# Interleaving chunks with moving weights and chunks with stationary weights on TensorE

**Profiler page.** How to read it: one execution, slowest core, us unless ns; L and a number is a source line. 1 busy time by engine, 2 the same in 40 slices (tenths; PEclk the granted TensorE clock), 3 DMA queues, 4 the chain that set the end, 5 groups by cost and what they waited for, 6 DMA issues and landing times.

```text
span 136.7 us, 2211 instructions
## 1 busy us (share of the span) xinstructions
PE 131.6 (96%) x878; PEld 105.4 (77%) x878; DVE 96.6 (71%) x159; ACT 75.2 (55%) x117; POOL 21.6 (16%) x43
## 2 busy tenths in 40 slices
PE   6799999999999999999999999999999999999992
PEld 2389899796896888997998977676675786658881
DVE  0574258719895597748498568898897997989561
ACT  0340180742964204256973367979892898975600
POOL 7102999000000000000008400000000070000000
DMA  3999999999999999888999999999996000000012
GB/s 117 420 278 420 434 417 427 422 422 422 422 415 417 422 422 422 324 307 331 385 298 381 419 386 422 417 300 340 355 328 266 14 5 0 0 0 0 5 31 85
DMA packets 6541, 39.97 MB, mean 292 GB/s; under 512 B 1210, under 2 KB 1402, under 8 KB 1924
## 3 DMA queue, kind: packets, MB, share of 16 engines
q1 hardware_dynamic: 5664, 38.54, 71.7%
q10 hardware_dynamic: 868, 1.31, 3.3%
HBM read 39.45 MB, written 0.39 MB: 291 GB/s over the span
## 4 chain that ended last, share of the span: by engine, by line
PE 91%; DMA 2%; DVE 2%; issue 2%; ACT 1%
PE acc L782 32%; PE acc L805 8%; PE acc L808 8%; PE acc L807 8%; PE stat L805 6%; PE stat L808 6%; PE stat L807 6%; DMA q<-xT 2%; PE aux L851 2%; PE aux L805 1%; PE aux L808 1%; PE aux L807 1%; PE acc L827 1%; PE aux L896 1%; PE aux L929 1%
## 5 line engine op out<-in xcount | busy, mean ns | idle before, releaser
L614 DVE TENSOR_TENSOR w_lo<-ring,w_hi 128x2048 fp32r<-128x2048 f32 x16 | 36.6, 2294 | 4.9 <-ACT w_hi L365 4.9
L365 ACT CAST w_hi<-ring 128x2048 fp32r<-128x2048 f32 x16 | 29.9, 1901 | 0.0
L620 DVE TENSOR_TENSOR w_lo<-ring,w_hi 128x1024 fp32r<-128x1024 f32 x16 | 18.8, 1219 | 1.4 <-ACT w_hi L374 1.3
L805 PE MATMUL acc<-w_hi,a_hi 128*96 128x512 f32 x40 | 16.2, 405 | 0.0
L782 PEld LDWEIGHTS acc<-xc,ring 128*128 128x128 f32 x128 | 15.3, 199 | 0.8 <-issue 0.7
L808 PE MATMUL acc<-w_hi,a_lo 128*96 128x512 f32 x40 | 15.8, 394 | 0.0
L807 PE MATMUL acc<-w_lo,a_hi 128*96 128x512 f32 x40 | 15.7, 393 | 0.0
L782 PE MATMUL acc<-xc,ring 128*128 128x96 f32 x128 | 15.4, 282 | 0.0
L782 PEld LDWEIGHTS acc<-q,ring 128*128 128x128 f32 x128 | 14.8, 192 | 0.2
L782 PEld LDWEIGHTS acc<-k,ring 128*128 128x128 f32 x128 | 14.8, 192 | 0.2
L782 PE MATMUL acc<-k,ring 128*128 128x96 f32 x128 | 14.9, 275 | 0.0
(11 more groups left out here) (166 smaller groups left out, 196.7 us busy)
## 6 DMA issues: line engine op xcount, KB each, us to landing
ring<-weights SPq DMA_DIRECT2D x36, 1024.0 KB, 10.0
q<-xT SPq DMA_DIRECT2D x1, 384.0 KB, 3.3
x_all<-x ACTq DMA_DIRECT2D x1, 384.0 KB, 5.5
hid_all<-bo ACTq DMA_DIRECT2D x1, 384.0 KB, 8.0
b_all<-b ACTq DMA_DIRECT2D x1, 384.0 KB, 9.1
out<-v2n SPq DMA_DIRECT2D x1, 192.0 KB, 2.1
out<-v2n SPq DMA_DIRECT2D x2, 96.0 KB, 1.7
cols_sb<-cols ACTq DMA_DIRECT2D x1, 56.0 KB, 3.5
```

The lines of the kernel that those rows point to most:

```text
L365: act.copy(w_hi[:, parts_of(c)], ring[:, c % RING]).then_inc(hi_done, 1)
L614: dve.tensor_tensor(w_lo[:, parts_of(c)], ring[:, c % RING], w_hi[:, parts_of(c)].bitcast(F32), ALU.subtract).then_inc(lo_done, 1)
L620: dve.tensor_tensor(w_lo[:, parts_of(c), part], ring[:, c % RING, part], w_hi[:, parts_of(c), part].bitcast(F32), ALU.subtract).then_inc(m ...
L805: nc.tensor.matmul(out_, hi[:, kt], w_hi[:, parts_of(c), i, first:end], start=(m != W2 and kg == 0 and i == 0), stop=False)
```

**Starting point.**

| what | value |
|---|---|
| median of 3 runs (lowest, highest) | 137.19 us (137.18, 137.29) |
| span of the profiled execution | 136.7 us |
| PE busy | 131.6 us (96%), 878 instructions |
| PEld busy | 105.4 us (77%) |
| DVE busy | 96.6 us (71%) |
| ACT busy | 75.2 us (55%) |
| DMA | 39.97 MB, mean 292 GB/s |

**Computes.**

```python
h = layernorm(x)
q = h @ wq.T + bq; k = h @ wk.T + bk; v = h @ wv.T + bv            # 1024 x 1024 each
q2 = heads(q @ wiq.T + biq); k2 = heads(k @ wik.T + bik); v2 = heads(v @ wiv.T + biv)
scores = einsum('hnd,hmd->hnm', q2, k2) / 8 + mask(edges)          # 16 heads, 96 x 96
x = x + (softmax(scores) @ v2) @ wo.T + bo
# then x = x + MoE(layernorm(x)): 8 experts, two of them weighted by a router
```

**Patch.** A new function `paired(cx, cs, ...)` issues the 12 products of a moving chunk cx and the first 12 of the 16 matmuls of a stationary chunk cs by turns, then the four that are left. It takes the place of a split_chunk and a stationary_chunk for (4, 5), (7, 8), (12, 13), (15, 16) and (18, 19). The transposes that stood between 7 and 8 now follow both. The orders of ScalarE, VectorE and the transfers are as before.

```diff
+            def paired(cx, cs, rhs, ready):
+                m, kg, h = chunk_of(cx)
+                first_lo = early_lo if cx in EARLY else lo_done
+                pe.wait_ge(first_lo, (EARLY if cx in EARLY else SPLIT).index(cx) + 1)
+                out_ = nat_bank[m, h][0:N, :]
+                w = ring[:, cs % RING].rearrange("p a b -> p (a b)").rearrange("p (t k j) -> p t k j", t=PER, k=KT)
+                def whole(step):
+                    t, kt = step // KT, step % KT
+                    if step == 0:
+                        landed(pe, cs)
+                        pe.wait_ge(evac, WHOLE.index(cs) - ACC + 1)
+                    if t == 0:
+                        ready(kt)
+                    return nc.tensor.matmul(acc_of(cs)[:, N * t:N * (t + 1)], w[:, t, kt], rhs[:, kt],
+                                            start=(kt == 0), stop=(kt == KT - 1))
+                for i in range(KG):
+                    kt = KG * kg + i
+                    if cx in EARLY and i == PER:
+                        pe.wait_ge(lo_done, SPLIT.index(cx) + 1)
+                    nc.tensor.matmul(out_, g_hi[:, kt], w_hi[:, parts_of(cx), i, :], start=(kg == 0 and i == 0),
+                                     stop=False)
+                    whole(3 * i)
+                    nc.tensor.matmul(out_, g_hi[:, kt], w_lo[:, parts_of(cx), i, :], start=False, stop=False)
+                    whole(3 * i + 1)
+                    last = nc.tensor.matmul(out_, g_lo[:, kt], w_hi[:, parts_of(cx), i, :], start=False,
+                                            stop=(kg == 1 and i == KG - 1))
+                    if i == KG - 1:
+                        last.then_inc(chunk_done, 1)
+                    whole(3 * i + 2)
+                for step in range(3 * KG, PER * KT):
+                    last = whole(step)
+                last.then_inc(chunk_done, 1)
...
-            split_chunk(4, g_hi, g_lo)
 
             def ready_q(kt):
-                if kt == 0:
-                    pe.wait_ge(evac, 4)
+                if kt % PER == 0:
+                    pe.wait_ge(evac, kt // PER + 1)
...
-            stationary_chunk(5, q, ready_q)
+            paired(4, 5, q, ready_q)
             split_chunk(6, g_hi, g_lo)
-            split_chunk(7, g_hi, g_lo)
+            paired(7, 8, q, nothing)
             pe.wait_ge(k_nat, 1)
             pe.wait_ge(keys_out, 3)
             natural_transposed(aux[0], nat, 0).then_inc(kT_done, 1)
-            stationary_chunk(8, q, nothing)
...
-            split_chunk(12, g_hi, g_lo)
-            stationary_chunk(13, k, nothing)
+            paired(12, 13, k, nothing)
...
-            split_chunk(15, g_hi, g_lo)
-            stationary_chunk(16, q, nothing)
+            paired(15, 16, q, nothing)
             stationary_chunk(17, k, nothing)
-            split_chunk(18, g_hi, g_lo)
-            stationary_chunk(19, k, nothing)
+            paired(18, 19, k, nothing)
```

**Predicted.** TensorE was taken to bound the kernel from 22 to 80 us; 137.2 - 1.2 (hidden loads) + 0.9 + 1.3 (stalls at the scores) = 138.2 us, range 136.7 to 139.2, slower by over 0.2% given 0.70.

**Effect.** Change in run time: +0.87%.

| | before | after |
|---|---|---|
| median of 20 runs each | 137.28 us | 139.25 us |
| lowest to highest | 137.0 to 139.42 us | 137.42 to 139.56 us |
| ratio, 95% interval | | 1.0087 [1.0046, 1.0127] |
| span of the profiled execution | 136.7 us | 135.9 us (its own time 137.61 us) |

What follows compares the result with a forecast made beforehand.

Steps and rivals of the forecast that it cites:

- The step on the gain: TensorE in the five pairs: one weight load hidden per stationary product following a moving one, 60 x 0.02 = 1.2 us saved.
- The step on the first wait: First scores, after chunk 12's later end: additions ready at 60.9, TensorE there at 60.05, a stall of 0.9 us.
- The step on the second wait: Second scores, after chunk 18's later end: additions ready at 81.7, TensorE there at 80.4, a stall of 1.3 us.
- The step on what follows: From 80 us on: ScalarE, about a microsecond later, gets that back in its idle gaps; no further loss counted.
- The strongest way to the other side: At the 60 places: 0.05 to 0.06 us saved each, 3.3 us against 2.2 of stalls, 136.1 us; faster given 0.23.

**Why the prediction was mostly right, and where its sizes were off.**

**The main cause of the slower kernel** is that issuing a chunk with moving weights and one with stationary weights by turns delays the end of the moving chunk, and ScalarE stands in program order waiting for just that end before it rounds the next chunk. Chunk 12 ended 2.8 us after its start when it ran alone, and 5.0 us after it when interleaved with 13. ScalarE's evacuation, its rounding of chunk 15 (1.9 us) and VectorE's low part of it (2.3 us) all follow that end, and only behind them in VectorE's order stand the additions that the scores need. TensorE waited 0.8 us at the first scores and 1.0 us at the second. With the rounding moved ahead of the evacuation in ScalarE's order, twice, the waits were gone and the stretch from the first product of chunk 4, where the two kernels begin to differ, to the end of the traced execution fell from 113.0 to 110.9 us (112.4 before the change). The same two moves in the kernel before changed nothing (112.5). With only the two pairs that feed such a chain interleaved the stretch was 114.0, with only the other three 111.5.

**The measured size of the loss.** Within one execution the change costs 0.5 to 0.6 us of that stretch, and twice the same (113.0 us in both traces of the changed kernel). The forecast was +1.0 us, the measured ratio 1.0087 is +1.2 us, and the medians of the 20 runs lie 2.0 apart. What goes beyond 0.6 isn't shown to be the change's. Taken group by group, the lower times have medians of 137.18 before and 137.74 after, the upper ones 139.08 and 139.28; the medians of all 20 lie further apart because 14 of the 20 of the changed kernel are upper ones and 8 of the 20 before, and a second session with the unaltered changed kernel had 4 upper ones of 12 and a ratio of 1.0032 [0.9983, 1.0082]. So the direction of the forecast held and its size was about twice the change's own. That 138.2 us lies near the 138.5 us which the ratio gives is in part luck, and the plain median of 139.25 us lies just above the range, which ended at 139.2.

**The step on the gain: right mechanism, undersized.** The forecast took 0.02 us for a load hidden, by giving 0.09 of a chunk's 3.54 us to its first pass, and 1.2 us for 60 places. (With its 0.111 us for the other 31 passes 0.10 is left; the plain difference from the chunk of 3.57 us, 0.03, was nearer.) A moving product and a stationary matmul took 0.454 us one after the other and 0.426 by turns, so a place saves 0.028 us. There are 56 new places and not 60, for in four of the five pairs the stationary chunk had followed the moving one before, and its first pass came cheap already. That makes 1.6 us, and with both waits away the kernel gained 112.4 - 110.9 = 1.5 us. With turns of two products and two stationary matmuls, which have 26 new places, it gained 0.6. The pass takes 0.111 us behind another pass and 0.083 behind a 512-column product. The page "TensorE: Matmul & The Clock Gate" of the Trainium skill, section "LDWEIGHTS (loading the stationary operand)", gives columns / 1.2 ns for a load, which by estimate is 107 ns for 128 columns. The 0.111 us a pass lies near it, but the four transposes of 96 x 128 values ahead of chunk 14, whose loads are of 128 columns too, take only 0.33 us together, 0.083 each, so that figure doesn't set the pace of every load. That the 0.028 us are part of a weight load fits the count of places; no run changed the load itself, so it is argued and not isolated.

**The step on the first wait: right, in part by luck.** The forecast had ScalarE's and VectorE's chain to the first scores end 2.4 us later, and TensorE wait 0.9 us for it; it waited 0.8. The chain came 2.15 us later and not 2.4, which alone would have made the wait shorter, but between the end of VectorE's addition and the start of the scores lie another 0.14 us that the forecast left out. Its own 12 x 0.02 us a pair would also have given 60.11 for TensorE's arrival and not 60.05.

**The step on the second wait: oversized.** Forecast 1.3 us at the scores of the last eight heads, measured 1.0. It set the end of the moving chunk 12 x 0.43 = 5.2 us after its start and so 2.4 late. But the last of the 12 stationary matmuls comes behind the last product: ScalarE's evacuation started 4.97 us after the chunk's start, and 2.82 before, so 2.15 late. VectorE's low part of chunk 22 besides took 2.29 us, and 2.44 before.

**The step on what follows: wrong.** The forecast let ScalarE catch up from 80 us on at no cost. The stretch behind the second wait was 0.32 us longer: the 16 passes of the scores took 0.92 us, not 0.85, and chunk 21's first product 0.43 us, not 0.23, because VectorE's low part of the values, behind the same late additions, ended at 81.18. TensorE's weight load waited 0.2 us for it. The lateness did stop there: from the second product of chunk 21 to VectorE's last addition both kernels take the same time within 0.03 us.

**The sum.** -1.6 + 0.8 + 1.0 + 0.3, and 0.1 for the first scores, which also took 0.92 us and not 0.85, make +0.6, the measured stretch; the forecast had -1.2 + 0.9 + 1.3 = +1.0. **The strongest way to the other side** wanted 0.05 us or more at each place, by the second load's being hidden or the moving products' getting shorter. Neither happened: moving products stayed at 0.23 us, and in turns of two the four passes took 0.42 us against 0.19 for the two of a turn of one, so each pass behind another stayed at 0.111.

**What to carry to other kernels.**

Interleaving two accumulation groups moves the end of the first one back, even where it makes the sum of both shorter. Before doing so, list who waits for that end and what stands behind this wait in their program order; work that doesn't need the result (here the rounding of the next chunk) belongs ahead of the wait. The gain itself can be counted: the number of new places where a short pass comes behind a long product, times the difference between its interval behind another pass and its interval behind such a product (here 56 x 0.028 us).

**What the runs showed of the hardware.**

**The opening is drawn anew at each execution.** TensorE begins with eight matmuls of zeros at 1.36 us, waits about a microsecond for VectorE, and goes on. The matmuls of 512 columns that follow two short ones took 0.43 us each in the execution traced before and 0.215 in the one after. That is half the pace and the full one, so 1.2 and 2.4 GHz are read from it here, though the column of the granted clock says 1.00 for the first 24 us in both. In the eight traces chunk 4 starts at 22.74, 22.85, 22.90, 23.19, 24.28, 24.34, 24.49 and 24.78 us; in the first four these matmuls took 0.215 us, in the last four 0.43. Up to there TensorE's program is the same in all of them. (At 23.19 the first chunk also landed 0.3 us late.) Between 22.74 and 24.78 TensorE's first matmul after its wait starts alike, at 5.72 and 5.73 us, so the 2.0 us are TensorE's own pace; the 29 runs of the kernel before in one session range from 136.96 to 139.26 us. The same page of the Trainium skill, section "What's actually happening", says that the moment of the rise varies from run to run, as the hardware's watch on activity doesn't start anew with the kernel, and calls the cost under 1% of a typical kernel. The eight traces agree that the moment varies and can't show why; their 2.0 us is 1.5% here, more than the change itself. An effect of 0.6 us had to be read from a point behind the opening: there the two traces of the changed kernel agree at 113.0 us, and the two without interleaving at 112.4 and 112.5.

**Interleaving two chunks whose results go to different banks costs TensorE nothing that the traces show.** Moving products took 0.23 us alone and between stationary matmuls alike.
